# A reordered step list in an attention and mixture-of-experts kernel: scores and sums in runs, fillers of ones elsewhere

## The chip, the cores and the metric

The kernel runs on the 8 cores of one Trainium2 chip. Each core takes 4 of the 32 samples and the cores exchange nothing. The metric is the device time in microseconds of the slowest core.

## The reference

All arithmetic is float32. `x` is (32, 56, 128), the context is (32, 1500, 128).

```python
# layer 0
x = x + cross_attention(layernorm(x), ctx)      # char2sub, sub2char interpolated, sigmoid gate between them
x = x + moe(layernorm(x))                       # 8 experts of 128, top 2 by score + bias, and 2 shared
# layer 1
x = x + (q + softmax(q @ k.T / sqrt(128)) @ v)  # k = ctx @ wi, v likewise, q = layernorm(x) @ wi, masked
x = x + moe(layernorm(x))                       # 8 experts of 176, top 2, and a gated shared expert of 352
```

In words: layer 0 lets the 56 rows of each sample attend over its 1,500 context rows (and a second, small attention the other way), mixes both results with a gate, and runs a mixture of experts. Layer 1 is another attention over the same context and another mixture of experts.

## The kernel before

A core holds its 4 samples as 2 pairs; the two samples of a pair stand on 64 partitions each. The key projection is folded into the query (`qk`), so a chunk of scores is `qk` times the raw transposed context, 500 of 1,500 columns at a time (`score:layer,pair,chunk`). VectorE takes a chunk's maximum while it moves it out of PSUM (`max`, `top`), ScalarE exponentiates (`exp`), TensorE transposes the probabilities (`turn`, copied out by ScalarE; `turnd`, by VectorE), and `sum` multiplies them with the context rows into a PSUM bank. The experts are tiles of 128 rows: `tile` (two products), `hu` (VectorE: silu times up), `inner`/`innerd` (the gates spread out and multiplied in), `down` (accumulated into a PSUM bank), then `y`, `yT`. Tiles with a third number are for one pair, the others for both.

One list of words, `STEPS`, sets the order of everything: every engine walks the same list and takes the steps that it has a part in, in that order, and six PSUM banks are handed out in a ring in the order of the list. `warm:k` is a filler: three products of a 128x128 tile of ones, whose result nobody reads. A tile that stands ahead of the last `lg` (router logits) of its layer gets its silu by tanh and one more VectorE operation.

Of the kernel before, what the change touches and what calls it, by code (L numbers as in the profile page):

```python
# [61 lines left out]


STEPS = """
    stats:0 warm:2 fuse:0 xnT:0 norm:0 qk score:0,0,0 score:0,0,1 max:0,0,0 max:0,0,1 kc rows score:0,0,2 fuse:1
    max:0,0,2 qs exp:0,0,0 top:0,0 exp:0,0,2 exp:0,0,1 score:0,1,0 max:0,1,0 vc s2 max:0,1,1 warm:4 score:0,1,1
    score:0,1,2 s2exp turn:0,0,0 max:0,1,2 s2mix turn:0,0,1 top:0,1 turnd:0,0,2 sum:0,0,0 p2 exp:0,1,1 exp:0,1,0 s2c
    sum:0,0,1 exp:0,1,2 sum:0,0,2 turn:0,1,0 avg:0,0 turn:0,1,1 turnd:0,1,2 on:0,0 sum:0,1,0 c2s:0 gate:0 mix:0
    stats:1,0 sum:0,1,1 sum:0,1,2 on:0,1 xnT:1,0 avg:0,1 norm:1,0 gate:1 c2s:1 mix:1 stats:1,1 tile:0,9,0 norm:1,1
    tile:0,8,0 xnT:1,1 hu:0,9,0 fuse:2 hu:0,8,0 tile:0,0,0 lg:0 hu:0,0,0 softmax:0 rank:0 tile:0,9,1 hu:0,9,1 gates:0  # L70
    tile:0,1,0 hu:0,1,0 tile:0,3 hu:0,7 tile:0,7 tile:0,5,0 tile:0,4 hu:0,3 hu:0,5,0 gt:0 tile:0,6 tile:0,2 hu:0,4
    hu:0,6 innerd:0,4 tile:0,0,1 inner:0,6 hu:0,2 hu:0,0,1 inner:0,1,0 innerd:0,3 down:0,9,1 down:0,4 penalty
    down:0,8,0 innerd:0,5,0 innerd:0,0 innerd:0,7 tile:0,5,1 down:0,3 innerd:0,2,0 down:0,5,0 down:0,0 down:0,1,0
    down:0,9,0 y:0,0 down:0,7,0 down:0,2,0 down:0,6 tile:0,1,1 down:0,7,1 inner:0,2,1 any hu:0,5,1 hu:0,1,1 yT:0,0
    down:0,2,1 stats:2,0 innerd:0,1,1 innerd:0,5,1 norm:2,0 tile:0,8,1 down:0,1,1 down:0,5,1 hu:0,8,1 anyrow xnT:2,0
    down:0,8,1 y:0,1 qw:0 yT:0,1 stats:2,1 score:1,0,1 max:1,0,1 norm:2,1 score:1,0,2 max:1,0,2 max:1,0,0 top:1,0
    score:1,0,0 xnT:2,1 qw:1 max:1,1,2 exp:1,0,2 score:1,1,2 max:1,1,1 exp:1,0,0 score:1,1,1 score:1,1,0 turnd:1,0,2
    exp:1,0,1 turn:1,0,0 max:1,1,0 top:1,1 turn:1,0,1 exp:1,1,1 sum:1,0,2 exp:1,1,0 avg:1,0 sum:1,0,0 exp:1,1,2
    sum:1,0,1 turn:1,1,0 turn:1,1,1 on:1,0 turnd:1,1,2 sum:1,1,0 o1:0 sum:1,1,1 sum:1,1,2 stats:3,0 avg:1,1 norm:3,0
    on:1,1 xnT:3,0 o1:1 tile:1,7,0 tile:1,13,0 tile:1,9,0 stats:3,1 hu:1,7,0 norm:3,1 hu:1,9,0 hu:1,13,0 tile:1,2,0  # L80
    xnT:3,1 hu:1,2,0 tile:1,11,0 lg:1 hu:1,11,0 softmax:1 rank:1 hu:1,12 tile:1,12 tile:1,11,1 tile:1,6 hu:1,11,1
    gates:1 hu:1,6 hu:1,3 hu:1,5 tile:1,3 hu:1,7,1 tile:1,5 hu:1,4 tile:1,7,1 tile:1,4 tile:1,10 tile:1,8 gt:1
    tile:1,9,1 hu:1,10 hu:1,8 tile:1,1 hu:1,9,1 innerd:1,4 tile:1,0 hu:1,1 inner:1,3 tile:1,13,1 hu:1,0 inner:1,1
    down:1,4 hu:1,13,1 inner:1,6 innerd:1,10 tile:1,2,1 innerd:1,11 innerd:1,0 down:1,3 hu:1,2,1 innerd:1,13 inner:1,5
    down:1,10 down:1,1 innerd:1,2 inner:1,9 down:1,6 innerd:1,7 down:1,11 inner:1,12,1 down:1,2 down:1,0 inner:1,12,0
    down:1,7 innerd:1,8 down:1,9,0 down:1,13 down:1,12,0 y:1,1 down:1,8 down:1,5 down:1,9,1 down:1,12,1 yT:1,0 yT:1,1
    y:1,0 warm:3
"""


# [1055 lines left out]
```

## Time and profile before

| | before |
|---|---|
| time, median of 3 runs | 101.19 us (101.09 to 101.24) |
| time of the profiled execution | 101.18 us |
| its span, first to last instruction (slowest core, core 7) | 99.4 us |
| spans of the 8 cores | 98.0 to 99.4 us |
| granted TensorE clock | 1.000 on cores 0 to 4, 0.983 on cores 5 to 7 |
| TensorE busy | 86.7 us (87%) |
| VectorE, ScalarE, GpSimd busy | 55.9, 38.4, 12.2 us |
| TensorE's share of the chain that ended last | 71% (VectorE 10%) |
| loads | 13.36 MB read, DMA engines full from 2.5 to 45 us |

The profile is of the slowest core. Times in it are measured from its first instruction. "Busy" of TensorE is modelled, since its products are pipelined: a product of float32 shows as two records, and a stretch of products back to back counts as busy at whatever speed it runs.

### The profile page before, as it was taken

The page shows a single profiled execution, that of the slowest core. Times are in us where ns is not written, and L with a number is a line of the kernel's source. Part 1 is how long each engine was busy: PE and PEld are TensorE (multiplying, and loading weights), DVE is VectorE, ACT ScalarE, POOL GpSimd, SP SyncE. Part 2 cuts the span into 40 slices and gives each one's busy share as a digit, 9 for nine tenths or more (in the row PEclk, how much of TensorE's full clock was granted, in tenths as well). Part 3 has the DMA queues.
Part 4 walks back from the last instruction along what each step waited for, and adds up shares of the span by engine and source line. Part 5 has one row for each costly group of instructions (what it writes and reads, how often), then busy time and mean ns, then how long its engine had stood idle before and what let it go on. Part 6 is the DMA issues. An engine that isn't in the chain of part 4 may idle for free.

```text
span 99.4 us, 1866 instructions; the slowest of 8 cores (98.0 to 99.4 us)
## 1 busy us (share of the span) xinstructions
PE 86.7 (87%) x628; PEld 67.6 (68%) x628; DVE 55.9 (56%) x206; ACT 38.4 (39%) x102; POOL 12.2 (12%) x33
## 2 busy tenths in 40 slices
PE   5367699999799973899999998899997799999993
PEld 5256225385588952899997743369985699989872
DVE  0140236378844546797777769472545889666331
ACT  3111000844475132473563102959401467454310
POOL 7020000200000022000041201000011200008600
PEclk9999999999999999958999999999999999999999
DMA  1989999999999999996000000000000000000001
GB/s 31 243 222 281 282 333 302 349 314 310 353 354 311 261 312 331 286 279 218 20 0 0 10 0 0 0 0 0 7 3 0 0 0 0 0 7 0 0 0 53
DMA packets 5352, 13.60 MB, mean 137 GB/s; under 512 B 512, under 2 KB 2816, under 8 KB 5088
## 3 DMA queue, kind: packets, MB, share of 16 engines
q1 hardware_dynamic: 5056, 12.57, 41.9%
q10 hardware_dynamic: 288, 0.92, 3.1%
q8 instruction: 5, 0.08, 0.4%
q14 instruction: 3, 0.02, 0.1%
HBM read 13.36 MB, written 0.13 MB: 136 GB/s over the span
## 4 chain that ended last, share of the span: by engine, by line
PE 71%; DVE 10%; issue 4%; POOL 2%; ACT 1%; DVEq 0%; ACTq 0%
PE ps L509 18%; PE ps L480 12%; PE ps L531 9%; PE ps L498 9%; PE ps L472 9%; PE ps L466 8%; PE ps L660 2%; POOL rstd L442 2%; PE ps L541 1%; DVE stats L786 1%; DVE xn L797 1%; DVE prob L871 1%; DVE mv L789 1%; DVE on L898 1%; DVE var L791 1%
## 5 line engine op out<-in xcount | busy, mean ns | idle before, releaser
L509 PE MATMUL ps<-xnT,up 128*128 128x112 f32 (+2 forms) x136 | 23.5, 324 | 0.0
L509 PEld LDWEIGHTS ps<-xnT,up 128*128 128x128 f32 (+1 forms) x136 | 21.3, 201 | 0.6
L480 PE MATMUL ps<-cols,qk 128*64 128x500 f32 x48 | 13.1, 670 | 1.3 <-DVE qk L803 0.8
L531 PE MATMUL ps<-hu,down 128*128 128x112 f32 (+2 forms) x64 | 12.2, 322 | 0.3 <-POOL hu L457 0.3
L498 PE MATMUL ps<-rows,pT 125*64 125x128 f32 (+1 forms) x192 | 12.0, 276 | 0.0
L998 DVE SCALAR_TENSOR_TENSOR hu<-sg,ps 128x112 f32<-128x112 f32 (+2 forms) x34 | 10.0, 315 | 2.1 <-ACT sg L736 1.7
L498 PEld LDWEIGHTS ps<-rows,pT 125*64 125x64 f32 (+1 forms) x192 | 10.4, 137 | 1.1 <-issue 0.7
L736 ACT ACTIVATE sg<-ps 128x224 f32<-128x224 f32 (+2 forms) x26 | 7.8, 315 | 8.2 <-PE ps L509 8.1
L531 PEld LDWEIGHTS ps<-hu,down 128*128 128x128 f32 (+1 forms) x64 | 9.3, 191 | 1.2 <-POOL hu L457 0.5
L442 POOL TENSOR_TENSOR rstd<-var,minus_half 128x1 f32<-128x1 f32 (+1 forms) x7 | 4.0, 571 | 42.5 <-DVE var L791 42.5
L457 POOL TENSOR_TENSOR hu<-hu,gate_rows 128x224 f32<-128x224 f32 (+1 forms) x10 | 5.5, 563 | 25.9 <-ACT gate_rows L685 25.9
L480 PEld LDWEIGHTS ps<-cols,qk 128*64 128x64 f32 x48 | 3.3, 147 | 6.8 <-issue 4.5
L871 DVE CUSTOM_DVE_ANT_0 prob<-ps,zeros 128x500 f32<-128x500 f32 x6 | 4.1, 680 | 5.9 <-issue 4.0
L1009 DVE TENSOR_TENSOR hu<-hu,ps 128x224 f32<-128x224 f32 (+2 forms) x16 | 5.4, 356 | 3.5 <-PE ps L660 3.5
L685 ACT COPY xnT<-ps 128x128 f32<-128x128 f32 (+1 forms) x7 | 2.0, 282 | 13.2 <-PE ps L466 13.1
L466 PEld LDWEIGHTS ps<-first_w,prob 128*128 128x128 f32 x48 | 5.2, 141 | 1.9 <-issue 1.1
L466 PE MATMUL ps<-first_w,prob 128*128 128x128 f32 x48 | 6.2, 277 | 0.0
L685 ACT COPY pT<-ps 128x512 f32<-128x512 f32 x8 | 4.3, 589 | 4.0 <-PE ps L466 4.0
L466 PE MATMUL ps<-first_w,xn 128*128 128x128 f32 x8 | 2.7, 358 | 3.4 <-DVE xn L797 3.3
L871 DVE CUSTOM_DVE_ANT_0 prob<-ps,penalty 128x500 f32<-128x500 f32 x6 | 4.1, 676 | 1.8 <-PE ps L480 1.5
L660 PE MATMUL ps<-gatesT,spread 96*128 96x224 bf16 (+2 forms) x26 | 4.9, 246 | 0.0
L466 PEld LDWEIGHTS ps<-first_w,xn 128*128 128x128 f32 x8 | 1.1, 154 | 5.1 <-DVE xn L797 5.0
(139 smaller groups left out, 110.3 us busy)
## 6 DMA issues: line engine op xcount, KB each, us to landing
rows<-in_ctx SPq DMA_DIRECT2D x12, 256.0 KB, 11.7
cols<-in_ctxT SPq DMA_DIRECT2D x6, 500.0 KB, 12.4
up<-in_up SPq DMA_DIRECT2D x1, 1760.0 KB, 23.8
up<-in_up SPq DMA_DIRECT2D x1, 1280.0 KB, 14.9
down<-in_down SPq DMA_DIRECT2D x1, 896.0 KB, 24.9
second_w<-in_second_w ACTq DMA_DIRECT2D x1, 770.0 KB, 8.7
down<-in_down SPq DMA_DIRECT2D x1, 640.0 KB, 18.4
spread<-in_spread SPq DMA_DIRECT2D x1, 336.0 KB, 23.7
```

Source lines behind the costliest of these rows:

```text
L442: pool.tensor_tensor(rstd[:, sl], var[:, sl], minus_half[:, sl], ALU.pow).then_inc(rstd_done, 1)
L466: mm = pe.transpose(ring(name)[0:rows_out, k * n:(k + 1) * n], t, W["ident"][0:n, 0:n])
L472: mm = pe.matmul(ring(name)[:, first:first + n], lhs, rhs, start=True, stop=True)
L480: mm = pe.matmul(ring(name)[HALF * half:HALF * half + HALF, 0:CHUNK], qk[:, s * PAIR + HALF * half:s * PAIR + HALF * half + HALF], cols[:, ...
L498: mm = pe.matmul(bank[HALF * half:HALF * half + HALF, :], pT[real_rows(s), s, j, HALF * half:HALF * half + HALF], rows[real_rows(s), s, ha ...
L509: mm = pe.matmul(ring(name)[0:M, part * n:part * n + n], up[layer][:, part, t * 128:t * 128 + M], xs, start=True, stop=True)
L531: mm = pe.matmul(ps[:, SUM_BANKS[b], real_columns(sl)], down[layer][0:M, t, :], hu[0:M, t, real_columns(sl)], start=first, stop=last)
L660: pe.matmul(ring(name)[0:M, 0:width(sl)], spread[layer][:, t, 0:M], real(gatesT[:, columns(sl)]), start=True, stop=True).then_inc(ring_fil ...
L685: act.copy(out, ring(name)[0:out.shape[0], 0:out.shape[1]]).then_inc(emptied(name), 1)
L736: act.activation(out, z, ACT.Silu).then_inc(silu_done, 1)
L871: dve.tensor_tensor_reduce(chunk_of_prob(s, c), scores, less, 1.0, LOWEST, ALU.add, ALU.max, tops[:, s, c:c + 1]).then_inc(emptied(name), 1)
L998: dve.scalar_tensor_tensor(out=hu[0:M, t, real_columns(sl)], in0=silu, scalar=scale, in1=ring(name)[0:M, n:2 * n], op0=ALU.mult, op1=ALU.m ...
```

## The change

Only the text of `STEPS` differs. The same steps are there, but for the numbers of the fillers, which are only names: before there are `warm:2` (first), `warm:4` (between two chunks of scores) and `warm:3` (last of all); after it there are `warm:4` (first), `warm:2` (behind `fuse:0`) and `warm:3` (between `xnT:0` and `qk`). The new list also puts score chunks and sums of a pair closer together (two or three in a row on TensorE), puts `kc` ahead of the scores, moves `fuse:2` and two more half tiles in front of `xnT:1,1`, and orders the tiles of both layers differently.

```diff
@@ -62,29 +62,29 @@
-    stats:0 warm:2 fuse:0 xnT:0 norm:0 qk score:0,0,0 score:0,0,1 max:0,0,0 max:0,0,1 kc rows score:0,0,2 fuse:1
-    max:0,0,2 qs exp:0,0,0 top:0,0 exp:0,0,2 exp:0,0,1 score:0,1,0 max:0,1,0 vc s2 max:0,1,1 warm:4 score:0,1,1
-    score:0,1,2 s2exp turn:0,0,0 max:0,1,2 s2mix turn:0,0,1 top:0,1 turnd:0,0,2 sum:0,0,0 p2 exp:0,1,1 exp:0,1,0 s2c
-    sum:0,0,1 exp:0,1,2 sum:0,0,2 turn:0,1,0 avg:0,0 turn:0,1,1 turnd:0,1,2 on:0,0 sum:0,1,0 c2s:0 gate:0 mix:0
-    stats:1,0 sum:0,1,1 sum:0,1,2 on:0,1 xnT:1,0 avg:0,1 norm:1,0 gate:1 c2s:1 mix:1 stats:1,1 tile:0,9,0 norm:1,1
-    tile:0,8,0 xnT:1,1 hu:0,9,0 fuse:2 hu:0,8,0 tile:0,0,0 lg:0 hu:0,0,0 softmax:0 rank:0 tile:0,9,1 hu:0,9,1 gates:0
-    tile:0,1,0 hu:0,1,0 tile:0,3 hu:0,7 tile:0,7 tile:0,5,0 tile:0,4 hu:0,3 hu:0,5,0 gt:0 tile:0,6 tile:0,2 hu:0,4
-    hu:0,6 innerd:0,4 tile:0,0,1 inner:0,6 hu:0,2 hu:0,0,1 inner:0,1,0 innerd:0,3 down:0,9,1 down:0,4 penalty
...
-    down:0,2,1 stats:2,0 innerd:0,1,1 innerd:0,5,1 norm:2,0 tile:0,8,1 down:0,1,1 down:0,5,1 hu:0,8,1 anyrow xnT:2,0
-    down:0,8,1 y:0,1 qw:0 yT:0,1 stats:2,1 score:1,0,1 max:1,0,1 norm:2,1 score:1,0,2 max:1,0,2 max:1,0,0 top:1,0
-    score:1,0,0 xnT:2,1 qw:1 max:1,1,2 exp:1,0,2 score:1,1,2 max:1,1,1 exp:1,0,0 score:1,1,1 score:1,1,0 turnd:1,0,2
-    exp:1,0,1 turn:1,0,0 max:1,1,0 top:1,1 turn:1,0,1 exp:1,1,1 sum:1,0,2 exp:1,1,0 avg:1,0 sum:1,0,0 exp:1,1,2
-    sum:1,0,1 turn:1,1,0 turn:1,1,1 on:1,0 turnd:1,1,2 sum:1,1,0 o1:0 sum:1,1,1 sum:1,1,2 stats:3,0 avg:1,1 norm:3,0
-    on:1,1 xnT:3,0 o1:1 tile:1,7,0 tile:1,13,0 tile:1,9,0 stats:3,1 hu:1,7,0 norm:3,1 hu:1,9,0 hu:1,13,0 tile:1,2,0
-    xnT:3,1 hu:1,2,0 tile:1,11,0 lg:1 hu:1,11,0 softmax:1 rank:1 hu:1,12 tile:1,12 tile:1,11,1 tile:1,6 hu:1,11,1
...
-    down:1,10 down:1,1 innerd:1,2 inner:1,9 down:1,6 innerd:1,7 down:1,11 inner:1,12,1 down:1,2 down:1,0 inner:1,12,0
-    down:1,7 innerd:1,8 down:1,9,0 down:1,13 down:1,12,0 y:1,1 down:1,8 down:1,5 down:1,9,1 down:1,12,1 yT:1,0 yT:1,1
-    y:1,0 warm:3
+    warm:4 stats:0 fuse:0 warm:2 xnT:0 exp:0,0,0 warm:3 norm:0 qk kc max:0,0,1 score:0,0,1 score:0,0,0 score:0,0,2 qs
+    fuse:1 max:0,0,0 max:0,0,2 exp:0,0,1 top:0,0 exp:0,0,2 max:0,1,0 score:0,1,0 exp:0,1,0 max:0,1,1 score:0,1,1
+    score:0,1,2 max:0,1,2 turn:0,0,0 top:0,1 s2 vc turnd:0,0,2 s2exp s2mix turn:0,0,1 exp:0,1,1 turn:0,1,0 avg:0,0
+    exp:0,1,2 sum:0,0,0 rows sum:0,0,1 sum:0,0,2 p2 turnd:0,1,2 on:0,0 turn:0,1,1 s2c gate:0 c2s:0 sum:0,1,0 mix:0
+    sum:0,1,1 sum:0,1,2 stats:1,0 avg:0,1 on:0,1 xnT:1,0 norm:1,0 gate:1 c2s:1 mix:1 fuse:2 tile:0,9,0 tile:0,1,0
+    stats:1,1 tile:0,0,0 tile:0,5,0 hu:0,9,0 xnT:1,1 norm:1,1 tile:0,8,0 hu:0,1,0 hu:0,5,0 hu:0,0,0 lg:0 tile:0,6
+    hu:0,8,0 softmax:0 rank:0 tile:0,3 gates:0 tile:0,0,1 hu:0,6 tile:0,4 tile:0,2 tile:0,1,1 hu:0,3 hu:0,0,1 tile:0,7
+    hu:0,2 hu:0,1,1 gt:0 hu:0,4 hu:0,7 inner:0,1,0 innerd:0,4 innerd:0,2,0 innerd:0,5,0 innerd:0,3 innerd:0,0
...
+    down:0,1,1 hu:0,8,1 down:0,2,1 innerd:0,5,1 norm:2,0 hu:0,9,1 tile:0,9,1 down:0,5,1 xnT:2,0 anyrow down:0,8,1
+    y:0,1 down:0,9,1 qw:0 yT:0,1 score:1,0,0 stats:2,1 max:1,0,0 norm:2,1 max:1,0,2 max:1,0,1 score:1,0,2 score:1,0,1
+    xnT:2,1 top:1,0 exp:1,0,1 qw:1 exp:1,0,2 max:1,1,0 score:1,1,0 max:1,1,2 score:1,1,1 max:1,1,1 exp:1,0,0
+    score:1,1,2 turn:1,0,1 top:1,1 turnd:1,0,2 turn:1,0,0 avg:1,0 sum:1,0,1 exp:1,1,0 exp:1,1,1 exp:1,1,2 sum:1,0,0
+    sum:1,0,2 turn:1,1,1 on:1,0 turnd:1,1,2 turn:1,1,0 o1:0 stats:3,0 sum:1,1,1 avg:1,1 sum:1,1,2 norm:3,0 sum:1,1,0
+    on:1,1 xnT:3,0 o1:1 tile:1,7,0 tile:1,11,0 stats:3,1 tile:1,13,0 hu:1,7,0 tile:1,2,0 xnT:3,1 norm:3,1 hu:1,11,0
+    tile:1,9,0 hu:1,13,0 lg:1 tile:1,12 hu:1,2,0 hu:1,9,0 tile:1,3 softmax:1 tile:1,6 rank:1 hu:1,12 hu:1,6 tile:1,9,1
...
+    tile:1,2,1 innerd:1,8 hu:1,13,1 down:1,6 innerd:1,11 inner:1,1 hu:1,2,1 down:1,4 down:1,8 innerd:1,2 down:1,12,0
+    innerd:1,0 inner:1,3 innerd:1,10 down:1,11 inner:1,5 innerd:1,13 inner:1,12,1 innerd:1,7 down:1,2 down:1,1
+    inner:1,9 down:1,3 y:1,1 down:1,13 down:1,7 y:1,0 down:1,5 down:1,10 down:1,9,0 down:1,0 down:1,9,1 down:1,12,1
+    yT:1,0 yT:1,1
```

## Rows read from the trace of the kernel before

**Rows 1.** Timeline, 0 to 16 us, all engines; columns: start, duration, engine, line, operation.

```profile
1.03 1.65 PE L541 MATMUL ps<-ones 128*128 128x128 f32 x6 [1.03 <-POOL masked L428]
...
2.65 0.49 SPq L403 DMA_DIRECT2D selT<-in_selT  x1
...
8.25 1.19 PE L472 MATMUL ps<-xnT,fused 128*128 128x256 f32 x2 [0.55 <-ACT xnT L685]
...
10.88 3.60 PE L480 MATMUL ps<-cols,qk 128*64 128x500 f32 x8 [0.80 <-DVE qk L803]
...
15.14 1.06 PE L480 MATMUL ps<-cols,qk 128*64 128x500 f32 x4
```

**Rows 2.** DMA issues; columns: transfer, count, size of each, microseconds from issue to landing.

```profile
selT<-in_selT SPq DMA_DIRECT2D x1, 256.0 KB, 12.0
```

**Rows 3.** Timeline of TensorE, 0 to 45 us.

```profile
20.92 0.83 PE L541 MATMUL ps<-ones 128*128 128x128 f32 x6
...
40.07 0.33 PE L466 MATMUL ps<-first_w,xn 128*128 128x128 f32 x1 [2.01 <-DVE xn L797]
```

More of the change, by code:

```diff
@@ L70 @@
-    tile:0,8,0 xnT:1,1 hu:0,9,0 fuse:2 hu:0,8,0 tile:0,0,0 lg:0 hu:0,0,0 softmax:0 rank:0 tile:0,9,1 hu:0,9,1 gates:0
-    tile:0,1,0 hu:0,1,0 tile:0,3 hu:0,7 tile:0,7 tile:0,5,0 tile:0,4 hu:0,3 hu:0,5,0 gt:0 tile:0,6 tile:0,2 hu:0,4
-    hu:0,6 innerd:0,4 tile:0,0,1 inner:0,6 hu:0,2 hu:0,0,1 inner:0,1,0 innerd:0,3 down:0,9,1 down:0,4 penalty
-    down:0,8,0 innerd:0,5,0 innerd:0,0 innerd:0,7 tile:0,5,1 down:0,3 innerd:0,2,0 down:0,5,0 down:0,0 down:0,1,0
-    down:0,9,0 y:0,0 down:0,7,0 down:0,2,0 down:0,6 tile:0,1,1 down:0,7,1 inner:0,2,1 any hu:0,5,1 hu:0,1,1 yT:0,0
@@ L80 @@
-    on:1,1 xnT:3,0 o1:1 tile:1,7,0 tile:1,13,0 tile:1,9,0 stats:3,1 hu:1,7,0 norm:3,1 hu:1,9,0 hu:1,13,0 tile:1,2,0
-    xnT:3,1 hu:1,2,0 tile:1,11,0 lg:1 hu:1,11,0 softmax:1 rank:1 hu:1,12 tile:1,12 tile:1,11,1 tile:1,6 hu:1,11,1
-    gates:1 hu:1,6 hu:1,3 hu:1,5 tile:1,3 hu:1,7,1 tile:1,5 hu:1,4 tile:1,7,1 tile:1,4 tile:1,10 tile:1,8 gt:1
-    tile:1,9,1 hu:1,10 hu:1,8 tile:1,1 hu:1,9,1 innerd:1,4 tile:1,0 hu:1,1 inner:1,3 tile:1,13,1 hu:1,0 inner:1,1
-    down:1,4 hu:1,13,1 inner:1,6 innerd:1,10 tile:1,2,1 innerd:1,11 innerd:1,0 down:1,3 hu:1,2,1 innerd:1,13 inner:1,5
@@ new lines @@
+    inner:0,6 innerd:0,1,1 penalty down:0,4 innerd:0,7 down:0,8,0 down:0,9,0 down:0,1,0 down:0,3 down:0,5,0 down:0,6
+    down:0,2,0 inner:0,2,1 down:0,0 tile:0,5,1 down:0,7,0 y:0,0 tile:0,8,1 any hu:0,5,1 yT:0,0 stats:2,0 down:0,7,1
+    down:0,1,1 hu:0,8,1 down:0,2,1 innerd:0,5,1 norm:2,0 hu:0,9,1 tile:0,9,1 down:0,5,1 xnT:2,0 anyrow down:0,8,1
+    y:0,1 down:0,9,1 qw:0 yT:0,1 score:1,0,0 stats:2,1 max:1,0,0 norm:2,1 max:1,0,2 max:1,0,1 score:1,0,2 score:1,0,1
+    xnT:2,1 top:1,0 exp:1,0,1 qw:1 exp:1,0,2 max:1,1,0 score:1,1,0 max:1,1,2 score:1,1,1 max:1,1,1 exp:1,0,0
@@ new lines @@
+    score:1,1,2 turn:1,0,1 top:1,1 turnd:1,0,2 turn:1,0,0 avg:1,0 sum:1,0,1 exp:1,1,0 exp:1,1,1 exp:1,1,2 sum:1,0,0
+    sum:1,0,2 turn:1,1,1 on:1,0 turnd:1,1,2 turn:1,1,0 o1:0 stats:3,0 sum:1,1,1 avg:1,1 sum:1,1,2 norm:3,0 sum:1,1,0
+    on:1,1 xnT:3,0 o1:1 tile:1,7,0 tile:1,11,0 stats:3,1 tile:1,13,0 hu:1,7,0 tile:1,2,0 xnT:3,1 norm:3,1 hu:1,11,0
+    tile:1,9,0 hu:1,13,0 lg:1 tile:1,12 hu:1,2,0 hu:1,9,0 tile:1,3 softmax:1 tile:1,6 rank:1 hu:1,12 hu:1,6 tile:1,9,1
+    hu:1,3 tile:1,5 hu:1,9,1 hu:1,5 gates:1 tile:1,11,1 hu:1,7,1 hu:1,11,1 tile:1,8 tile:1,7,1 hu:1,8 tile:1,1
@@ L88 @@
+    tile:1,0 gt:1 hu:1,0 hu:1,1 tile:1,4 inner:1,6 tile:1,10 hu:1,4 innerd:1,4 hu:1,10 tile:1,13,1 inner:1,12,0
+    tile:1,2,1 innerd:1,8 hu:1,13,1 down:1,6 innerd:1,11 inner:1,1 hu:1,2,1 down:1,4 down:1,8 innerd:1,2 down:1,12,0
+    innerd:1,0 inner:1,3 innerd:1,10 down:1,11 inner:1,5 innerd:1,13 inner:1,12,1 innerd:1,7 down:1,2 down:1,1
+    inner:1,9 down:1,3 y:1,1 down:1,13 down:1,7 y:1,0 down:1,5 down:1,10 down:1,9,0 down:1,0 down:1,9,1 down:1,12,1
+    yT:1,0 yT:1,1
 """
```

## Prediction

> TensorE bounds this kernel: it is busy for 87% of the span, so time is won only where it idles or runs slowly. The change acts on two such places.
>
> The first is the start. The granted clock shows full there, yet two chunks of scores take 3.60 us at 10.88 us, and one chunk later takes 1.06 us [rows 1]. The early ones run at about half speed, at 1.2 instead of 2.4 GHz, after idle stretches of 0.55 and 0.80 us. The new order fills these stretches, with ones behind the first products, with ones behind the transposes, and with kc ahead of the scores. A filler costs 1.65 us slow and 0.83 us fast [rows 1, 3], so the two may push qk back by up to 1 us; if the clock has risen by then, qk's 1.19 us shrinks and the scores start near 11.1 us, at about 1 us each. The three scores and kc then end near 14.1 us; before they ended at 16.2. That is 2.1 us won. The middle filler leaves the busy path: 0.7 more. But qs now follows at once and needs selT, which lands at 2.65 + 12.0, near 14.7 us [rows 1, 2]: 0.6 us lost. Net 2.2 us.
>
> The second place is the wait of 2.01 us for the second pair's norm [rows 3]. fuse:2 and two more half tiles are put in front of it, roughly 1 us of work that is done anyway, less about 0.3 us for two more tanh forms on VectorE. Net 0.7 us.
>
> The last filler ran beside the final store, so dropping it gives nothing. The other reorderings I take as even; later weight loads and new small waits may give back 0.5 us. In sum 101.2 - 2.2 - 0.7 + 0.5 = 98.8 us.
>
> The strongest way to slower: the clock doesn't rise earlier, the two fillers cost 2 us ahead of qk, the exponentials wait longer behind the runs of scores, and denser work lowers the granted clock further in the experts: 102.0 us.
>
> I predict 98.8 us, range 97.2 to 100.9. Chances: faster 0.82, same 0.06, slower 0.12.

## The result, and the profile after

| | before | after |
|---|---|---|
| time, median | 101.22 us (101.09 to 101.31, 4 runs) | 97.37 us (97.30 to 97.68, one of 104.94 left out) |
| ratio | | 0.963, 95% interval 0.960 to 0.965 |
| profiled execution: its time, its span | 101.18 us, 99.4 us (core 7) | 97.39 us, 95.6 us (core 4) |
| spans of the cores | 98.0 to 99.4 us | 94.2 to 95.6 us |
| granted TensorE clock in the profile | 0.983 on cores 5 to 7 | 0.999 or 1.000 on all |
| last score chunk of layer 0 ends, 8 cores | 23.4 to 24.5 us | 19.9 to 21.0 us |
| last sum of layer 0 ends, and the mean of the 8 cores | 34.9 to 36.0, 35.26 us | 31.5 to 33.0, 32.34 us |
| from `xnT:1,1` to the first scores of layer 1 | 17.1 us on cores 0 to 4, 18.3 on 5 to 7 | 17.0 us on all |
| from there to the last `down` | 37.8 us | 37.6 us |

Some executions have two or all four cores of one die at a lower granted clock (104.94 us in one of the new kernel, 104.84 and 104.68 in two with the first filler alone, 111.15 in one with the wait open, 103.39 in one with ones in the wait of before, 112.82 in one of before) and are left out of every ratio, as are some with late cores on either die (four of six of the old list with moved fillers, four of ten with the wait open, one of ten with ones in the wait of before).

The kernel is 3.85 us faster. TensorE's timeline of the slowest core at the start answers to [rows 1] and [rows 3]; columns are start, duration, operation, count, and in brackets the idle time before it with what ended it.

```profile
1.03 1.65 PE L541 MATMUL ps<-ones 128*128 128x128 f32 x6 [1.03 <-POOL masked L428]
...
6.04 1.63 PE L541 MATMUL ps<-ones 128*128 128x128 f32 x6
...
7.89 1.49 PE L541 MATMUL ps<-ones 128*128 128x128 f32 x6
...
9.17 1.06 PE L472 MATMUL ps<-xnT,fused 128*128 128x256 f32 x2
...
10.60 0.68 PE L472 MATMUL ps<-xnT,second_w 128*128 128x256 f32 x2
...
11.77 1.90 PE L480 MATMUL ps<-cols,qk 128*64 128x500 f32 x8 [0.49 <-DMA cols<-in_ctxT]
...
13.86 1.06 PE L480 MATMUL ps<-cols,qk 128*64 128x500 f32 x4 [0.19 <-DMA cols<-in_ctxT]
...
14.85 1.13 PE L472 MATMUL ps<-selT,second_w 128*128 128x512 f32 x2
...
16.80 2.03 PE L480 MATMUL ps<-cols,qk 128*64 128x500 f32 x8
...
19.63 1.06 PE L480 MATMUL ps<-cols,qk 128*64 128x500 f32 x4 [0.81 <-DMA cols<-in_ctxT]
```

Two chunks of scores take 1.90 us where they took 3.60, the middle filler is gone, and TensorE now waits for the context to arrive: 0.49, 0.19 and 0.81 us. The chain of waits of the same core says so too (start, duration, what):

```profile
4.88 14.70 DMA cols<-in_ctxT
...
19.63 1.06 PE ps L480 x4
```

The first attention ends with the last sum. On the core where it comes last, it ended at 36.00 us before (core 3):

```profile
34.03 1.97 PE L498 MATMUL ps<-rows,pT 128*64 128x128 f32 x32
```

and ends at 32.95 us after (core 4):

```profile
30.11 2.84 PE L498 MATMUL ps<-rows,pT 128*64 128x128 f32 x48
```

The transfer that `qs` needs is as late as before [rows 2], but the scores ahead of it end at 14.9 us, so it costs nothing:

```profile
selT<-in_selT SPq DMA_DIRECT2D x1, 256.0 KB, 11.9
```

The early clock isn't what all cores have. Seven cores took 2.74 to 3.05 us for their three chunks (core 4 with a wait in between), but core 7 of the same execution took 4.56 us, and its last sum of layer 0 still ended at 32.63 us, 0.3 us ahead of core 4's:

```profile
10.65 1.20 PE L472 MATMUL ps<-xnT,second_w 128*128 128x256 f32 x2
11.78 4.56 PE L480 MATMUL ps<-cols,qk 128*64 128x500 f32 x12
...
18.22 2.74 PE L480 MATMUL ps<-cols,qk 128*64 128x500 f32 x12
...
29.79 2.84 PE L498 MATMUL ps<-rows,pT 128*64 128x128 f32 x48
```

Later on core 4, the wait for the second pair's norm [rows 3] has shrunk from 2.01 to 0.28 us (0.89 on most cores), but three waits for VectorE stand behind it that had no match there before, 1.08 us together:

```profile
37.76 0.33 PE L466 MATMUL ps<-first_w,xn 128*128 128x128 f32 x1 [0.28 <-DVE xn L797]
...
43.29 0.99 PE L509 MATMUL ps<-xnT,up 128*128 128x224 f32 x4 [0.23 <-DVE hu L998]
...
44.87 1.32 PE L660 MATMUL ps<-gatesT,spread 96*128 96x112 bf16 x8 [0.47 <-DVE gatesT L983]
...
52.49 0.47 PE L531 MATMUL ps<-hu,down 128*128 128x112 f32 x2 [0.38 <-DVE hu L1009]
```

Finally the granted clock. In the kernel before, core 7 fell to half behind that wait; stretches of its trace (stretch, busy time of PE, PEld, DVE, ACT and POOL, granted clock, DMA share, GB/s):

```profile
39.00:42.00 3.00, 1.93 (x17) 1.93 (x18) 1.61 (x9) 0.82 (x4) 0.55 (x1) 0.99 0.98 301
42.00:45.00 3.00, 3.00 (x11) 2.78 (x11) 2.73 (x15) 2.22 (x5) 0.00 (x0) 0.50 0.94 273
45.00:47.00 2.00, 2.00 (x13) 1.90 (x13) 1.35 (x7) 0.78 (x3) 0.00 (x0) 0.91 0.69 224
```

A granted clock of 0.50 is 1.2 instead of 2.4 GHz. It makes the stretch from `xnT:1,1` to the first scores of layer 1 1.17 us longer (18.31 against 17.14 us on the cores without it). In the new kernel's profile no core has it.

### The profile page after: what moved, and what is told of

Read it like the earlier page. It is cut to its first block, busy times and chain, and to the rows that moved or that the text cites. A ratio compares the mean times of both kernels' runs of the same rounds, so it can differ in the third digit from the quotient of the medians.

```text
span 95.6 us, 1866 instructions; the slowest of 8 cores (94.2 to 95.6 us)
## 1 busy us (share of the span) xinstructions
PE 83.8 (88%) x628; PEld 67.6 (71%) x628; DVE 55.5 (58%) x208; ACT 38.5 (40%) x102; POOL 12.2 (13%) x33
## 4 chain that ended last, share of the span: by engine, by line
PE 64%; DMA 15%; DVE 7%; SPq 4%; issue 4%; POOL 2%; ACT 0%; DVEq 0%; ACTq 0%
PE ps L509 17%; DMA cols<-in_ctxT 15%; PE ps L498 12%; PE ps L466 10%; PE ps L531 9%; PE ps L480 7%; PE ps L472 5%; SPq L397 3%; PE ps L660 3%; POOL rstd L442 2%; DVE xn L797 1%; DVE stats L786 1%; DVE on L898 1%; DVE x L772 1%; DVE mv L789 1%
## 5 line engine op out<-in xcount | busy, mean ns | idle before, releaser
L509 PE MATMUL ps<-xnT,up 128*128 128x112 f32 (+2 forms) x136 | 21.9, 310 | 0.6 <-DMA up<-in_up 0.3
L509 PEld LDWEIGHTS ps<-xnT,up 128*128 128x128 f32 (+1 forms) x136 | 20.0, 189 | 1.2 <-DMA up<-in_up 0.5
L480 PE MATMUL ps<-cols,qk 128*64 128x500 f32 x48 | 11.5, 596 | 2.0 <-DMA cols<-in_ctxT 1.5
L531 PE MATMUL ps<-hu,down 128*128 128x112 f32 (+2 forms) x64 | 11.7, 318 | 0.4 <-DVE hu L1009 0.4
L531 PEld LDWEIGHTS ps<-hu,down 128*128 128x128 f32 (+1 forms) x64 | 9.8, 193 | 0.9 <-DVE hu L1009 0.6
L736 ACT ACTIVATE sg<-ps 128x224 f32<-128x224 f32 (+2 forms) x24 | 7.1, 319 | 7.0 <-PE ps L509 6.4
L706 ACT ACTIVATE prob<-prob,ntop 128x500 f32<-128x500 f32 x6 | 4.3, 717 | 10.5 <-DVE ntop L881 10.5
L541 PE MATMUL ps<-ones 128*128 128x128 f32 x18 | 4.8, 438 | 1.0 <-POOL masked L428 1.0
L1009 DVE TENSOR_TENSOR hu<-hu,ps 128x224 f32<-128x224 f32 (+2 forms) x16 | 4.9, 354 | 1.3 <-PE ps L660 1.2
## 6 DMA issues: line engine op xcount, KB each, us to landing
down<-in_down SPq DMA_DIRECT2D x1, 896.0 KB, 23.4
```

Of the source, the lines that this page charges most:

```text
L480: mm = pe.matmul(ring(name)[HALF * half:HALF * half + HALF, 0:CHUNK], qk[:, s * PAIR + HALF * half:s * PAIR + HALF * half + HALF], cols[:, ...
L509: mm = pe.matmul(ring(name)[0:M, part * n:part * n + n], up[layer][:, part, t * 128:t * 128 + M], xs, start=True, stop=True)
L531: mm = pe.matmul(ps[:, SUM_BANKS[b], real_columns(sl)], down[layer][0:M, t, :], hu[0:M, t, real_columns(sl)], start=first, stop=last)
L736: act.activation(out, z, ACT.Silu).then_inc(silu_done, 1)
```

## The experiments

Milestones below are of the profiled execution of each kernel. "Sums" is the end of layer 0's last sum, on the core where it comes last and as the mean of the eight cores; "stage" is the time from `xnT:1,1` to the first scores of layer 1, shortest to longest core.

| kernel | sums: latest | mean | stage | longest span | ratio to before (95%) |
|---|---|---|---|---|---|
| before | 36.00 | 35.26 | 17.1 to 18.3 | 99.4 | 1 |
| after | 32.95 | 32.34 | 17.0 | 95.6 | 0.963 (0.960 to 0.965) |
| new list, old places of the fillers | 34.92 | 33.92 | 17.0 | 97.5 | 0.985 (0.982 to 0.989) |
| new list, first filler alone | 33.49 | 32.78 | 16.9 | 95.9 | none; 97.68 and 99.13 us |
| old list, new places of the fillers | 35.47 | 34.37 | 17.1 to 18.3 | 99.7 | 0.991 (0.985 to 0.996), on two of six |
| new first attention, old list behind it | 34.57 | 32.54 | 17.1 to 20.0 | 98.7 | 0.989 (0.986 to 0.993) |
| new list, the wait open again | 33.09 | 32.28 | 18.3 to 20.9 | 99.5 | 0.991 (0.987 to 0.995), on five of ten |
| the same, with ones in the wait | 33.17 | 32.34 | 18.3 | 96.9 | 0.978 (0.973 to 0.982) |
| before, with ones in the wait | 36.13 | 35.50 | 17.3 | 99.2 | 0.996 (0.993 to 1.000) |

A filler takes a PSUM bank of the ring, so adding or dropping one also shifts which bank every later step gets. With two fillers fewer the stage took 16.94 instead of 17.04 us and the part behind it 37.47 instead of 37.61. That may be the banks; no run separates it, so a difference of 0.2 us behind a filler has no shown cause.

### The new list with the fillers where they were (old_fillers)

```diff
-    warm:4 stats:0 fuse:0 warm:2 xnT:0 exp:0,0,0 warm:3 norm:0 qk kc
+    warm:2 stats:0 fuse:0 xnT:0 exp:0,0,0 norm:0 qk kc
...
-    max:0,1,0 score:0,1,0 exp:0,1,0
+    max:0,1,0 score:0,1,0 warm:4 exp:0,1,0
...
-    yT:1,0 yT:1,1
+    yT:1,0 yT:1,1 warm:3
```

> The new list of steps, with the three fillers of ones back in the places of before (first of all, between the first and second score chunk of the second pair, last of all). Theory F, the fillers made the gain (they raise TensorE's clock ahead of the scores): nearly 2 us of the 3.8 us come back, time 99.0 to 99.8 us, and the first scores take 3.6 us again for two chunks. Theory O, the order of scores, sums and their neighbours made it (the middle filler no longer stands in the way, and the last score chunk waits for its transfer anyhow): the scores start cold, yet the last chunk ends within 0.5 us of where it did, time 97.3 to 98.0 us.

It took 99.48 us (ratio 0.985): half of the gain is lost. The timeline of its core 7 (its lines are numbered one lower: L479 is the score product, L540 the filler):

```profile
9.93 1.20 PE L471 MATMUL ps<-xnT,second_w 128*128 128x256 f32 x2
11.99 5.27 PE L479 MATMUL ps<-cols,qk 128*64 128x500 f32 x12 [0.86 <-DMA cols<-in_ctxT]
...
19.31 1.06 PE L479 MATMUL ps<-cols,qk 128*64 128x500 f32 x4
20.30 0.94 PE L540 MATMUL ps<-ones 128*128 128x128 f32 x6
21.16 1.90 PE L479 MATMUL ps<-cols,qk 128*64 128x500 f32 x8
```

The three chunks took 3.63 to 5.27 us on the eight cores, by when the clock rose, and the filler stood in the path for another 0.94. The time lies in the range of theory F; the next run shows that it was too simple.

### The new list with the first filler alone (no_early)

```diff
-    warm:4 stats:0 fuse:0 warm:2 xnT:0 exp:0,0,0 warm:3 norm:0 qk kc
+    warm:4 stats:0 fuse:0 xnT:0 exp:0,0,0 norm:0 qk kc
```

> The new list with the first filler alone: no ones behind fuse:0 and xnT:0, and none in the middle. It tells what old_fillers lost by a late rise of the clock from what its middle filler (0.8 us) cost. If the late rise is the cause: the first three score chunks take 3.6 to 5.3 us on most cores, as there, and the time is 98.4 to 99.3 us. If the middle filler was the cause: 97.3 to 98.0 us.

Two of its times count, 97.68 and 99.13 us, too few for a ratio. In the profiled one (97.68 us) every core's clock rose late, 3.94 to 5.27 us for the three chunks: what was expected of the late rise, at the time that was expected of the middle filler. Its core 5:

```profile
11.76 5.27 PE L480 MATMUL ps<-cols,qk 128*64 128x500 f32 x12 [1.15 <-DMA cols<-in_ctxT]
16.96 1.12 PE L472 MATMUL ps<-selT,second_w 128*128 128x512 f32 x2
...
18.91 2.74 PE L480 MATMUL ps<-cols,qk 128*64 128x500 f32 x12
```

Core 0 of the kernel with the old fillers also started its scores at 11.75 us and also took 5.27 us for three chunks, but ended the last chunk at 22.65 us; this core ended it at 21.65. So the middle filler costs 1.0 us on these two cores (1.1 on the mean of the sums, 33.92 and 32.78). Against the new kernel the latest sums end 0.54 us later here (33.49, 32.95; 0.44 on the mean), and the longest span is 0.3 us longer. The execution of 99.13 us had one core at a granted 0.982 with the longest span, 97.3 us; the next longest was 96.5.

### The old list with the fillers in their new places (fillers_only)

```diff
-    stats:0 warm:2 fuse:0 xnT:0 norm:0 qk
+    warm:4 stats:0 fuse:0 warm:2 xnT:0 warm:3 norm:0 qk
...
-    max:0,1,1 warm:4 score:0,1,1
+    max:0,1,1 score:0,1,1
...
-    y:1,0 warm:3
+    y:1,0
```

> The list of before, only with the three fillers where the new list has them (first, behind fuse:0, between xnT:0 and qk). Theory F: 99.0 to 99.6 us, since the scores run at the full clock and the middle filler (0.83 us) is off the path. Theory O: the two early fillers push qk back by about 0.8 us and the clock gives back as much; only the middle filler's 0.8 us remains, time 100.2 to 100.8 us.

Its six executions took 99.8 to 101.7 us. The ratio of 0.991 rests on the two lowest alone (99.76 and 100.59); the median of all six, 101.54 us, is no faster than before and above both expectations. The profiled one, of 101.55 us, shows why they scatter. Core 0, then core 7 (lines one lower again):

```profile
7.93 1.49 PE L540 MATMUL ps<-ones 128*128 128x128 f32 x6
9.21 1.06 PE L471 MATMUL ps<-xnT,fused 128*128 128x256 f32 x2
...
11.72 3.51 PE L479 MATMUL ps<-cols,qk 128*64 128x500 f32 x8 [0.80 <-DVE qk L802]
...
21.66 1.90 PE L479 MATMUL ps<-cols,qk 128*64 128x500 f32 x8
...
33.41 1.97 PE L497 MATMUL ps<-rows,pT 128*64 128x128 f32 x32
```

```profile
7.52 1.36 PE L540 MATMUL ps<-ones 128*128 128x128 f32 x6
8.72 0.60 PE L471 MATMUL ps<-xnT,fused 128*128 128x256 f32 x2
...
10.45 1.90 PE L479 MATMUL ps<-cols,qk 128*64 128x500 f32 x8 [0.80 <-DVE qk L802]
...
19.40 1.90 PE L479 MATMUL ps<-cols,qk 128*64 128x500 f32 x8
```

The same fillers, and one core has the full clock at 8.7 us, the other only behind its first two chunks of scores, and its last chunk ends 2.26 us later. Four of the eight cores took 3.5 to 3.6 us for the first two chunks. Core 0, the slowest, also fell to a granted 0.50 from 42 to 46 us. The slowest core sets the time, so fillers alone win nothing sure, though the sums end 0.9 us earlier on the mean. With the same fillers and about equally late cores, the new list ended its sums at 32.63 us (core 7 of the new kernel), this one at 35.38 (core 0): there the order is worth 2.75 us. With equally early cores it is less: 33.67 us here (core 6, scores from 11.62 us) against 32.32 and 32.95 (cores 0 and 4 of the new kernel, scores from 11.71 and 11.77). On the mean it is 2.0.

### The new first attention, then the old list (new_head)

```diff
     gate:1 c2s:1 mix:1
-    fuse:2 tile:0,9,0 tile:0,1,0 stats:1,1 tile:0,0,0 tile:0,5,0 hu:0,9,0 xnT:1,1 norm:1,1
+    stats:1,1 tile:0,9,0 norm:1,1 tile:0,8,0 xnT:1,1 hu:0,9,0 fuse:2 hu:0,8,0
...
```

All that follows is in the order of before as well, without its last filler.

> The new list up to mix:1 (the whole first attention, with its fillers), then the list of before for all that follows (no filler at the end). If the first attention holds the whole gain, as the milestones of the undisturbed cores say (2.1 to 3.6 us at its end): 97.2 to 97.9 us. Rival, the new order of the experts and of the second attention carries a part of its own, as the prediction had it with 0.7 us: 98.0 to 98.9 us.

It took 100.02 us, above both expectations. The last scores end as in the new kernel on seven cores (19.9 to 21.1 us, core 4 at 22.1), but six cores then run at half clock for a stretch, and their stage takes 18.3 to 20.0 us instead of 17.1. Core 7:

```profile
36.00:39.00 3.00, 1.43 (x11) 1.43 (x11) 1.59 (x7) 0.79 (x4) 0.55 (x1) 0.89 1.04 343
39.00:42.00 3.00, 3.00 (x13) 2.93 (x14) 2.24 (x12) 1.92 (x4) 0.00 (x0) 0.50 0.97 309
42.00:45.00 3.00, 3.00 (x11) 2.78 (x11) 1.63 (x10) 0.72 (x2) 0.00 (x0) 0.50 0.99 271
```

The better start is given back here: an open wait of 1.84 us precedes it on this core. Core 4, the slowest by 0.1 us, lost 1.8 us of its time earlier: behind a wait of 1.54 us for context columns its granted clock fell to 0.50 at 20.3 us, one chunk took 1.86 us, and its sums ended at 34.57 us, the next core's at 32.76. So this run changes the wait and all the experts at once, and one core is late for another reason too; the next two change the wait alone.

### The new list with the wait open again (gap_open)

```diff
-    fuse:2 tile:0,9,0 tile:0,1,0 stats:1,1 tile:0,0,0 tile:0,5,0 hu:0,9,0 xnT:1,1 norm:1,1
+    tile:0,9,0 tile:0,1,0 stats:1,1 hu:0,9,0 xnT:1,1 fuse:2 tile:0,0,0 tile:0,5,0 norm:1,1
```

> The new list, but fuse:2 and the half tiles tile:0,0,0 and tile:0,5,0 stand behind xnT:1,1 again, so that TensorE has only two half tiles for the wait on the second pair's norm. The prediction's term: 0.7 to 1.0 us lost, 98.1 to 98.4 us. Rival, the filled wait only moved work whose followers wait for VectorE (gates, gate tile copies) in the same stage: within 0.3 us of the new kernel, 97.1 to 97.7 us.

100.3 us by the ratio (101.2 times 0.991): far above both expectations. The five executions behind it took 99.44 to 100.79 us; four others took 101.05 to 101.84. The stage took 18.3 us on the two cores that stayed at the full clock there (1.25 more than 17.04: the moved work shows), and 19.5 to 20.9 on the six that fell. Five of these fell right behind the wait, which was 1.67 to 2.00 us on them; core 1 fell only at 46 us, behind two waits of 0.53 and 0.47. Core 5, span 99.5 us:

```profile
36.00:39.00 3.00, 1.10 (x8) 1.10 (x9) 1.87 (x8) 0.69 (x3) 0.55 (x1) 0.94 1.09 361
39.00:42.00 3.00, 3.00 (x15) 2.96 (x14) 1.35 (x7) 0.85 (x4) 0.00 (x0) 0.50 0.99 291
42.00:45.00 3.00, 3.00 (x10) 2.75 (x10) 2.69 (x15) 2.15 (x4) 0.00 (x0) 0.50 0.97 241
```

### The same, with ones in the wait (gap_ones)

```diff
-    tile:0,9,0 tile:0,1,0 stats:1,1
+    tile:0,9,0 tile:0,1,0 warm:5 warm:6 stats:1,1
```

> The new list with fuse:2, tile:0,0,0 and tile:0,5,0 behind xnT:1,1 (as in the run gap_open), and two fillers of ones in their place, ahead of xnT:1,1: TensorE is kept busy in the wait, but no work of the kernel is moved into it. Theory C (the wait matters because TensorE's granted clock falls to half behind it on some cores): no core shows a fall behind 37 us, the stage from xnT:1,1 to the first scores of layer 1 takes 18.2 to 18.4 us on every core (17.04 in the new kernel plus the 1.14 us of work that isn't hidden) instead of 18.3 to 20.8, and the time is 98.3 to 98.9 us. Theory W (only the work moved into the wait matters, the falls come from elsewhere): falls as in gap_open and a time of 99.4 to 101 us.

99.16 us (ratio 0.978), against 0.991 without the ones. The profiled execution shows no fall on any core, and the stage is 18.27 to 18.32 us on all eight; core 4's ones and core 5's clock:

```profile
36.02 1.52 PE L541 MATMUL ps<-ones 128*128 128x128 f32 x12
37.98 0.33 PE L466 MATMUL ps<-first_w,xn 128*128 128x128 f32 x1 [0.45 <-DVE xn L797]
```

```profile
36.00:39.00 3.00, 2.95 (x26) 2.76 (x26) 1.54 (x7) 1.15 (x5) 0.55 (x1) 1.00 1.04 308
39.00:42.00 3.00, 3.00 (x22) 3.00 (x21) 2.48 (x13) 1.77 (x4) 0.00 (x0) 1.00 1.00 312
42.00:45.00 3.00, 2.47 (x15) 2.27 (x14) 2.79 (x14) 1.77 (x7) 0.00 (x0) 1.00 0.96 283
```

Theory C holds: ones, which compute nothing, win 1.3% here, and the clock is what changed. The time lies 0.3 us above its range; the other three executions have one core each at 0.982 or 0.983, as after a fall. They have no profile that says where it was, so the ones make falls rare, not impossible.

### The kernel before with ones in the wait (before_ones)

```diff
-    tile:0,8,0 xnT:1,1
+    tile:0,8,0 warm:5 warm:6 xnT:1,1
```

> The kernel before, with two more fillers of ones behind tile:0,8,0, in TensorE's wait of 2.01 us ahead of xnT:1,1, and nothing else changed. Theory C (part of what the change won is that TensorE's clock no longer falls behind this wait on some cores): no core shows a fall between 40 and 48 us, the stage from xnT:1,1 to the first scores of layer 1 takes 17.1 to 17.2 us on every core instead of 17.1 or 18.3, and the time is 100.1 to 100.7 us, as the slowest core is then one whose clock rose late in the scores. Theory W (the falls cost nothing that counts, since the slowest core is late anyhow): within 0.3 us of before, 100.9 to 101.5 us.

101.11 us, with 101.58 for the kernel before beside it, ratio 0.996 (0.993 to 1.000): the clock is as theory C had it, the time in the range of W. The falls are gone (granted clock 1.000 on all cores in nine of ten executions), yet other cores are late from the start and now set the time. The stage is 17.33 us on every core, 0.2 more than without the ones. Core 3, span 99.2 us:

```profile
38.77 1.52 PE L541 MATMUL ps<-ones 128*128 128x128 f32 x12
40.94 0.33 PE L466 MATMUL ps<-first_w,xn 128*128 128x128 f32 x1 [0.66 <-DVE xn L797]
```

So taking away the falls won the kernel before about 0.4 us, by the interval between nothing and 0.75 us.

## Why the prediction was right, and where a term was not

The forecast was 98.8 us, a gain of 2.4; measured were 97.37 us, a gain of 3.85. That is inside the forecast range of 97.2 to 100.9, by 0.17 us. The main cause is the start of the kernel, which the forecast put first: the last sum of the first attention ends 3.05 us earlier on the core where it comes last (36.00 to 32.95 us) and 2.9 us earlier on the mean of the eight cores (35.26 to 32.34). But it comes about differently than forecast: the new order of the steps, which the forecast took as even, and the filler taken from between two chunks of scores (the middle filler below) made more of it than the early rise of TensorE's clock. And a second cause was missing, falls of that clock behind a wait later on.

Between the slowest cores of the two profiles (spans of 99.4 and 95.6 us) the difference is 2.3 us up to the transposes of the second pair's norm (`xnT:1,1`), 1.3 us in the stage from there to the first scores of the second attention, nearly all of it clock, and 0.2 us behind.

**The start, forecast 2.2 us.** The forecast had ones at the start raise TensorE's clock ahead of the scores. They do on most cores: seven of eight took 2.74 to 3.05 us for three chunks, where before two took 3.60. They don't on all: one core of the new kernel still took 4.56 us, and was not the latest at the end of the attention. With the new list and only the first filler, the clock was late on all eight cores (3.94 to 5.27 us for three chunks), yet the sums ended only 0.44 us later on the mean and that execution took 97.68 us, 0.3 more than the new kernel; a second one took 99.13 us, so what the two early fillers are worth isn't settled. In the old list the moved fillers won nothing on the cores that stayed late: the last scores ended at 23.6 us, as before, though the middle filler was gone. The Trainium skill's page "TensorE: Matmul & The Clock Gate", section "Part 1: The HAM clock gate", says that the moment of the rise shifts from run to run. That the cores of one execution differ in the same way is inferred from it, and the trace agrees: three chunks took 3.63 to 5.27 us on the eight cores of the new list with the old fillers.

What carried the start:

- The middle filler left the path: 1.0 us. Two cores with the same start and the same 5.27 us for three chunks ended their last chunk at 22.65 us with it and at 21.65 without; on the mean of the sums it is 1.1 us. The forecast had 0.7.
- The order itself, which the forecast took as even beyond `kc`. With the fillers in their old places it made the sums end 1.3 us earlier on the mean (35.26 to 33.92), with the new places 2.0 us (34.37 to 32.34), and 2.75 us on two about equally late cores (35.38 and 32.63). `kc` fills TensorE's 0.80 us wait for `qk`. And from the second pair's first chunk of scores to the last sum, the same products take 14.4 us (18.22 to 32.63) instead of 16.7 (18.72 to 35.38) on those two cores. Of these 2.25 us, 0.96 are idle time that is gone, mainly a wait of 0.46 us for p2's input and one of 0.51 for its copy. The other 1.3 are busy time, 14.41 instead of 15.70 us with 158 records of products in both, now with scores and sums in fewer and longer runs; that the runs are the reason is not tested by itself.
- The loads cap it. The forecast had the three chunks and `kc` end near 14.1 us; on the slowest core of the new kernel they end at 14.9, after waits of 0.49 and 0.19 us for context columns, and a third of 0.81 us follows, none of which the forecast had. This is probably also why an early clock is worth so little in the new order. The wait of 0.6 us for `selT` that the forecast had doesn't show.

With the new list and the old fillers the kernel took 99.48 us: about 1.7 of the 3.85 us belong to the order (the filled wait below included), and 2.1 to moving the fillers once the order is there, about half of that for the middle one.

**The filled wait, forecast 0.7 us.** This is the step that failed. About 1 us of work (`fuse:2` and two half tiles) was to be hidden in TensorE's wait of 2.01 us for the second pair's norm, and the other reorderings were taken as even, with 0.5 us for new small waits. The hiding works: with that work put back behind the wait, the stage from `xnT:1,1` to the second attention took 18.29 instead of 17.04 us on the cores at full clock, 1.25 more. But the new order of the experts takes this back. Without the hiding it is 1.15 us longer than the old order (17.14), and even with it has waits of 0.23, 0.47 and 0.38 us for VectorE that the old one lacked. Both together win 0.1 us.

What the filling really does is keep TensorE's clock up. In the kernel before, three of eight cores fell to a granted 0.50 (1.2 GHz) behind this wait and lost 1.17 us. With the wait opened again in the new list, and nothing else changed, six of eight cores fell, five of them right behind the wait; the stage grew by up to 3.8 us, 2.5 of it clock, and the kernel took 100.3 us by its ratio of 0.991. With nothing but ones in the same wait it took 99.16 us, and no core fell in its profile. With the new first attention and the whole old list behind it, so without the filling too, it took 100.02 us: 2.6 of the 3.85 us are gone, though one of its two slowest cores had lost 1.8 us of this earlier, by a fall at 20 us behind a wait for context columns. The same page of the Trainium skill, section "Why this matters for your kernels", warns of idle gaps between bursts of products, but of longer ones. Here the measurement differs and decides: the clock fell to 0.50 right behind waits of 1.64 to 2.01 us, on some cores.

**Why neither is worth its full price alone.** The time is that of the slowest of eight cores. In the kernel before, the clock rose late on all cores, on two of them so late that the third chunk was slow too (1.48 and 1.58 us instead of 1.06; spans of 99.1 us without a fall), and three others fell later (99.2 to 99.4 us). Ones in the wait of the old kernel, which took away the falls, won 0.4 us, with an interval that reaches down to nothing. The change made both rare or harmless, not impossible: the late core of the new kernel isn't the last, and no core of its profile falls, but in two other executions, of 97.35 and 97.68 us, one or two cores have a granted 0.978 to 0.982, as after a fall. Without a profile of these it is open where.

**The rest.** The last filler gives nothing, as forecast: from the last `down` to the end are 3.2 us in both. The second attention and the last experts won 0.2 us (37.8 to 37.6). The 0.5 us that the forecast set aside for new small waits did come, and more: the 1.15 us above.

## What to carry to other kernels

Look at every core, not the slowest alone: a cause that sits on three cores of eight, like a fall of the clock behind one wait, is worth little (0.4 us) until the other way of being late is gone too. Then its return costs more than the work that it touches: 2.9 us here, with 1.25 us of work. Steps moved into a wait of TensorE earn by keeping its clock as well as by hiding their time, so price a filled wait by the granted clock behind it, and look at what the move opens further on. A filler of ones belongs where TensorE would idle, never between products that are ready.

## What the runs showed of the hardware

- Behind a wait of 1.6 to 2.0 us, with one of 0.5 to 0.7 us some 2 to 3 us ahead of it, the granted clock fell to 0.50 on some cores and not on others of the same execution: three of eight in the kernel before, six of eight with the new start and the old experts, five of eight with the wait opened in the new list. It cost the stage 1.17 us on the three cores of before, and 2.5 us (20.83 against 18.29, the wait open in the new list) to 2.8 us (19.95 against 17.13, the new start with the old experts) where it lasted longer.
- The rise at the start is as uneven: with the same fillers and starts within 0.5 us, one core ran its products with `qk` in 0.60 us and another in 1.06, and their score chunks ended 2.26 us apart. The granted clock of the profile read 1.00 there on both, so the durations must be read for the rise.
- Not every slow start is a late rise. On one core with the wait opened and one with the new start and the old experts, the products with `qk` were fast (0.60 and 0.66 us), a wait of 1.53 and 1.46 us for context columns followed, and the granted clock from 12 to 14 us read 0.58 and 0.61: their three chunks took 4.43 us each. In all, 8 of 32 cores in the four profiles with the new start took 4.4 us or more, these two among them.
